# A post-LayerNorm transformer block with ternary feed-forward weights: byte-pair stores from SyncE, Wo staged through SBUF, slots laid out anew, paired LayerNorm sums

## The edit

Each pair of quantized tiles goes into one int8 buffer of 128 x 2048, as 64, 0 or -64, whose bits read as FP8 are 2, 0 and -2; SyncE stores the pair. The factor 2 is taken back by 0.25 in the normalized x and 0.5 in b1. Wo, cast DRAM to DRAM by GpSimd's queue before, is loaded by SyncE, cast by GpSimd into the same two buffers and stored by SyncE. The sums of x and of x squared become one item: 64 columns of ones each, side by side in one bank. The slots of the held Q projections, `wo` of block 0, the second threshold and the later items move.

```diff
-THR1_AT, THR2_AT = 18, 40
+THR1_AT, THR2_AT = 18, 42
-ROOM = (2.6, 3.8, 1.3)
+ROOM = (2.0, 2.0, 0.4)
...
     held = q_items(4, 1) + q_items(5, 1)
-    for n, slot in enumerate((25, 25, 25, 26, 26, 26, 27, 27)):
-        fill[slot].append(("wo", 0, n))
-    fill[28] += held[0:2]
-    fill[29] += held[2:4] + [("st1", 0, 0), ("st1", 0, 1)]
-    fill[30] += held[4:6]
-    fill[31] += held[6:8]
-    spread(fill, 32, 2, f1_items(0))
+    spread(fill, 24, 2.0, wo_items(0))
+    for n in range(4):
+        fill[17 + n] += held[2 * n:2 * n + 2]
+    fill[28] += [("st1", 0, 0)]
+    spread(fill, 32, 2.0, f1_items(0))
...
-    spread(fill, 67, 3.3,
+    spread(fill, 66, 3.5,
...
-    spread(fill, 89, 4, late)
+    spread(fill, 87, 4.0, late)
...
-    pack(3, [("gamma", i, 0) for i in range(2, 32)])
+    pack(3, [("gamma", i, 0) for i in range(2, 32)], 2.0)
...
-        pack(THR1_AT + 1 + n * 2 // 3, [("gamma", i, 0)], 1.3)
+        aux[THR1_AT + 1 + int(n * 0.717)].append(("gamma", i, 0))
...
-QUANT_AT = [at + 1.5 + n * 0.63 for at in (THR1_AT, THR2_AT) for n in range(32)]
+QUANT_AT = [at + 1.0 + n * 0.68 for at in (THR1_AT, THR2_AT) for n in range(32)]
...
-STAGE_KEY = {("x", 3): 1.5, ("x", 4): 4.5, ("x", 5): 8.5}
+STAGE_KEY = {("x", 3): -1.0, ("x", 4): 5.5, ("x", 5): 11.0}
+STAGE_KEY.update({("wo", hc): 13.6 + 0.01 * hc for hc in range(DCH)})
...
-        qout = [sb(f"qout{i}", [128, 1024], BF16) for i in range(NQO)]
+        qout = [sb(f"qout{i}", [128, 2048], I8) for i in range(NQO)]
...
             def quant_load(i):
...
+                if i < 3:
+                    wo_store(DCH - 3 + i)
+                elif i >= 4 and i % 2 == 0:
+                    quant_store(i // 2 - 2)
+
+            def wo_store(hc):
+                sync.wait_ge(sem["stg"], WO_STAGE + hc + 1)
+                sync.dma_start(wob[hc], qout[hc % NQO][:, :].bitcast(BF16)).then_inc(sem[f"qout{hc % NQO}"], 16)
+
+            def quant_store(j):
+                sync.wait_ge(sem["q2cmp"], 2 * j + 2)
+                sync.dma_start((w1q if j < 16 else w2q)[j % 16], qout[j % NQO][:, :].bitcast(FP8)
+                               ).then_inc(sem[f"qout{j % NQO}"], 16)
...
-            for hc in range(DCH):
-                gpsimd.wait_ge(sem["q1red"], 25 + hc)
-                gpsimd.dma_start(wob[hc], woP[hc]).then_inc(sem["wos"], 16)
...
             def ternary(i):
                 gpsimd.wait_ge(sem["qb"], i + 1)
-                if i >= NQO:
-                    gpsimd.wait_ge(sem[f"qout{i % NQO}"], 16 * (i // NQO))
-                gpsimd.tensor_scalar(qout[i % NQO][:, :], qld[(NSTAGE + i) % 3][:, :], -ROUND, 1.0, ALU.add, ALU.mult
+                j = i // 2
+                if i % 2 == 0:
+                    gpsimd.wait_ge(sem[f"qout{j % NQO}"], 16 * ((DCH + j) // NQO))
+                gpsimd.tensor_scalar(qout[j % NQO][:, (i % 2) * 1024:(i % 2 + 1) * 1024], qld[(NSTAGE + i) % 3][:, :], -ROUND, 64.0, ALU.add, ALU.mult
                                      ).then_inc(sem["q2cmp"], 1)
...
-            def quant_store(i):
-                gpsimd.wait_ge(sem["q2cmp"], i + 1)
-                dst = (w1q if i < 32 else w2q)[(i % 32) // 2][:, (i % 2) * 1024:(i % 2 + 1) * 1024]
-                gpsimd.dma_start(dst, qout[i % NQO][:, :]).then_inc(sem[f"qout{i % NQO}"], 16)
...
+                    tensor.matmul(out[0:64, :], ones_bf[:, :], x, start=(dc == 0), stop=(dc == DCH - 1),
+                                  tile_position=(0, 0))
+                    if kind == "st1":
+                        tensor.wait_ge(sem["sq1"], DCH * k + dc + 1)
+                    mm = tensor.matmul(out[64:128, :], ones_bf[:, :], sq[:, c],
+                                       start=(dc == 0), stop=(dc == DCH - 1), tile_position=(0, 64))
                 mm.then_inc(sem["g"], 1)
...
-                cut = 4 if c in SQRT_AT else 2
+                cut = 3 if c in SQRT_AT else 2
...
-                vector.tensor_tensor(QT_r[:, k, dc, :], xk[:, c], rstd1[:, :], ALU.mult
-                                     ).then_inc(sem["x2b"], 1)
+                vector.scalar_tensor_tensor(QT_r[:, k, dc, :], xk[:, c], 0.25, rstd1[:, :], ALU.mult, ALU.mult
+                                            ).then_inc(sem["x2b"], 1)
...
+                    vector.tensor_single_scalar(mean[0:64, :], src[0:64, :], 1.0 / DM, ALU.mult)
+                    vector.tensor_single_scalar(mean[64:128, :], src[0:64, :], 1.0 / DM, ALU.mult
+                                                ).then_inc(sem["mean"], 1)
...
+                    vector.scalar_tensor_tensor(var_sb[0:64, :], src[64:128, :], 1.0 / DM, var_sb[0:64, :],
+                                                ALU.mult, ALU.subtract)
+                    vector.scalar_tensor_tensor(var_sb[64:128, :], src[64:128, :], 1.0 / DM,
+                                                var_sb[64:128, :], ALU.mult, ALU.subtract
+                                                ).then_inc(sem["gd"], 1)
```

More of the change, by code:

```diff
@@ L11 @@
 FP8 = mybir.dt.float8e4
+I8 = mybir.dt.int8
 AF = mybir.ActivationFunctionType
@@ L142, in plan @@
         first += wo_items(1)[3 * dc - 3:3 * dc] + f2_items(0, dc, dc + 1)
-    first += f2_items(0, 4, 5) + [("st1", 1, 0), ("st1", 1, 1)] + f2_items(0, 5, 8)
+    first += f2_items(0, 4, 5) + [("st1", 1, 0)] + f2_items(0, 5, 8)
     spread(fill, 48, 2.1, first, (58, 62))
-    spread(fill, 67, 3.3,
-           f1_items(1)[:6] + [("st2", 0, 0), ("st2", 0, 1)] + f1_items(1)[6:]
+    spread(fill, 66, 3.5,
+           f1_items(1)[:6] + [("st2", 0, 0)] + f1_items(1)[6:]
            + f2_items(1, 0, 1) + wo_items(2) + f2_items(1, 1, 4)
-           + [("st1", 2, 0), ("st1", 2, 1)] + f2_items(1, 4, 8), (81, 85))
-    late = (f1_items(2)[:6] + [("st2", 1, 0), ("st2", 1, 1)] + f1_items(2)[6:]
+           + [("st1", 2, 0)] + f2_items(1, 4, 8), (81, 85))
+    late = (f1_items(2)[:6] + [("st2", 1, 0)] + f1_items(2)[6:]
             + f2_items(2, 0, 1) + wo_items(3) + f2_items(2, 1, 4)
-            + [("st1", 3, 0), ("st1", 3, 1)] + f2_items(2, 4, 8)
-            + f1_items(3)[:6] + [("st2", 2, 0), ("st2", 2, 1)] + f1_items(3)[6:]
-            + f2_items(3, 0, 8) + [("st2", 3, 0), ("st2", 3, 1)])
-    spread(fill, 89, 4, late)
+            + [("st1", 3, 0)] + f2_items(2, 4, 8)
+            + f1_items(3)[:6] + [("st2", 2, 0)] + f1_items(3)[6:]
+            + f2_items(3, 0, 8) + [("st2", 3, 0)])
+    spread(fill, 87, 4.0, late)
     where = {item: c for c in range(NSLOT) for item in fill[c]}
@@ L177, in plan @@
             square_at[c + 1] = [(k, dc) for dc in range(DCH)]
-        c = where[("st1", k, 1)]
+        c = where[("st1", k, 0)]
         if k == 0:
@@ L187, in plan @@
             pack(where[("f1", k, 0)], [("scale1", k, dc) for dc in range(DCH)])
-        c = where[("st2", k, 1)] + (1 if k < 3 else 0)
+        c = where[("st2", k, 0)] + (1 if k < 3 else 0)
         sqrt_at[c] = SQRT_OF[("st2", k)]
@@ L265, in sync_order @@
         loads.append((AUX_AT[("gamma", i - 4, 0)] + 0.6 if i >= 4 else -1, "gamma", i, 0))
-        loads.append((QUANT_AT[i - 3] if i >= 3 else 12 + i, "quant", i, 0))
+        loads.append((QUANT_AT[i - 3] if i >= 3 else 14 + i, "quant", i, 0))
     for (kind, k, t), m in TILES.items():
@@ L273, in sync_order @@
         loads.append((STAGE_KEY.get((kind, k), -2 + 0.01 * n) + 0.8 * h * ((kind, k) in STAGE_KEY), "stage", n + 3, 0))
+    loads += [(QUANT_AT[62] + 0.01, "store", 30, 0), (QUANT_AT[63] + 0.7, "store", 31, 0)]
     loads.append((AUX_AT[("gamma", NPASS - 1, 0)] + 1, "x", 1, 0))
@@ L280 @@
          + [("x", 0, h) for h in range(4)] + [("wk", 1, 0)] + [("wq", 1, h) for h in range(4)]
-         + [("x", cb, h) for cb in (3, 4, 5) for h in range(4)])
+         + [("x", cb, h) for cb in (3, 4, 5) for h in range(4)] + [("wo", hc, 0) for hc in range(DCH)])
 NSTAGE = len(STAGE)
 STAGE_DONE = {(kind, k): max(n for n, t in enumerate(STAGE) if t[:2] == (kind, k)) + 1 for kind, k, _ in STAGE}
-STAGE_KEY = {("x", 3): 1.5, ("x", 4): 4.5, ("x", 5): 8.5}
-SEMS = ("consts", "xf0", "xf1", "xf2", "xf3", "wqc", "stg", "xcast", "q0", "q0a", "q0d", "lds", "vrl", "bl", "wos",
+STAGE_KEY = {("x", 3): -1.0, ("x", 4): 5.5, ("x", 5): 11.0}
+STAGE_KEY.update({("wo", hc): 13.6 + 0.01 * hc for hc in range(DCH)})
+WO_STAGE = NSTAGE - DCH
+SEMS = ("consts", "xf0", "xf1", "xf2", "xf3", "wqc", "stg", "xcast", "q0", "q0a", "q0d", "lds", "vrl", "bl", "bh",
         "qin0", "qin1", "qin2", "qin3", "q1red", "gpart", "thr", "vch",
@@ L323, in build_nc @@
         b2_sb = sb("b2_sb", [128, DCH], F32)
-        ones_bf = sb("ones_bf", [128, 128], BF16)
+        ones_bf = sb("ones_bf", [128, 64], BF16)
         ones_f32 = sb("ones_f32", [128, 128], F32)
@@ L393, in load_tile @@
                 if kind == "wo" and k == 0:
-                    sync.wait_ge(sem["wos"], 16 * DCH)
+                    sync.wait_ge(sem[f"qout{t % NQO}"], 16 * (t // NQO + 1))
                 if kind == "wo":
@@ L399, in load_tile @@
                     if k == 0:
```

(72 more changed lines are left out.)

## The computation

```
# attention: 16 query heads, 4 key/value heads, head size 64, window 1024
scores = 30 * tanh((q @ k.T / 8) / 30)
p = softmax(where((j <= i) & (j > i - 1024), scores, -1e30))
x = layernorm(x + (p @ v) @ Wo.T)
# feed-forward, d_ff = 4096, weights quantized on the chip
quantize(W) = clip(round(W / (mean(abs(W)) + 1e-5)), -1, 1)
x = layernorm(x + relu(x @ quantize(W1).T + b1) @ quantize(W2).T + b2)
```

## The kernel as it stood

| what | value |
|---|---|
| time, median of 3 (lowest to highest) | 1014.65 us (1010.88 to 1103.46) |
| the profiled execution, its own time | 1014.21 us |
| span of its slowest core (all: 998.5 to 1012.7) | 1012.7 us |
| TensorE busy | 881.0 us (87%) |
| ScalarE busy | 621.7 us (61%) |
| DVE busy | 516.1 us (51%) |
| GpSimd busy | 434.0 us (43%) |
| largest shares of the chain that ended last | PE 48%, ACT 19%, DVE 14%, issue 9%, DMA 8% |

### One profiled run, no edit

How to read it: one execution, slowest core, us unless ns; L and a number is a source line. 1 busy time by engine, 2 the same in 40 slices (tenths; PEclk the granted TensorE clock), 3 DMA queues, 4 the chain that set the end, 5 groups by cost and what they waited for, 6 DMA issues and landing times.

```text
span 1012.7 us, 18750 instructions; the slowest of 8 cores (998.5 to 1012.7 us)
## 1 busy us (share of the span) xinstructions
PE 881.0 (87%) x6692; PEld 374.9 (37%) x6692; DVE 516.1 (51%) x635; ACT 621.7 (61%) x489; POOL 434.0 (43%) x404
## 2 busy tenths in 40 slices
PE   3797977977597799998789998999999999999993
PEld 1343433323133344443233333334434444444441
DVE  1156865777975754555673322426624344642126
ACT  0399998966677699998777877768677110011000
POOL 2422114788937499999350160006206104517002
PEclk9899999989789899999899999999999999999997
DMA  8889699999438987886111133311211642224212
GB/s 225 223 256 317 226 263 213 283 266 284 114 114 260 331 220 197 237 228 164 33 42 43 45 133 131 89 43 51 65 53 54 219 123 64 84 62 145 85 42 84
DMA packets 58954, 154.69 MB, mean 153 GB/s; under 512 B 7024, under 2 KB 15472, under 8 KB 57968
## 3 DMA queue, kind: packets, MB, share of 16 engines
q1 hardware_dynamic: 48384, 135.65, 42.6%
q0 software_dynamic: 9904, 16.78, 8.4%
q10 hardware_dynamic: 576, 1.05, 0.3%
HBM read 138.78 MB, written 18.87 MB: 156 GB/s over the span
## 4 chain that ended last, share of the span: by engine, by line
PE 48%; ACT 19%; DVE 14%; issue 9%; DMA 8%; SPq 1%; POOL 1%; DVEq 0%; ACTq 0%; POOLq 0%
PE gps L714 17%; PE gps L700 14%; ACT Pst L868 10%; ACT Tst L850 7%; PE gps L668 4%; PE spsP L759 4%; PE pvO L789 4%; DVE QT L964 3%; PE gps L689 2%; DVE den_sb L894 2%; DMA qin<-w1P 2%; DVE var_sb L1043 2%; DMA qld<-wkP 2%; PE pvD L796 2%; DMA w1q<-qout 2%
## 5 line engine op out<-in xcount | busy, mean ns | idle before, releaser
L850 ACT ACTIVATE Tst<-spsP 128x1024 f32<-128x1024 f32 x288 | 278.4, 1023 | 84.5 <-PE spsP L759 64.2
L868 ACT ACTIVATE Pst<-Tst,cm 128x3072 bf16<-128x3072 f32 x96 | 274.0, 2854 | 12.6 <-ACT Tst L850 0.9
L700 PE MATMUL gps<-QT,ring 128*128 128x512 bf16 x1024 | 238.2, 388 | 19.7 <-DVE hT L1018 10.1
L714 PE MATMUL gps<-hT,ring 128*128 128x512 bf16 x1024 | 230.5, 382 | 6.3 <-DVE hT L1018 2.6
L759 PE MATMUL spsP<-QT,KT 64*64 64x512 bf16 x1152 | 112.2, 398 | 51.4 <-ACT Tst L850 44.9
L700 PEld LDWEIGHTS gps<-QT,ring 128*128 128x128 fp8e4 x1024 | 97.8, 99 | 153.7 <-issue 48.3
L714 PEld LDWEIGHTS gps<-hT,ring 128*128 128x128 fp8e4 x1024 | 97.5, 98 | 134.1 <-issue 23.6
L1018 DVE TENSOR_SCALAR hT<-gps,b_sb 128x512 bf16<-128x512 f32 x77 | 57.0, 748 | 156.3 <-PE gps L700 155.9
L833 ACT ACTIVATE hT<-gps,b_sb 128x512 bf16<-128x512 f32 x51 | 34.9, 685 | 119.8 <-PE gps L700 119.8
L789 PE MATMUL pvO<-Pst,Vv 128*32 128x512 bf16 x1152 | 104.1, 392 | 5.1 <-DVE QT L898 5.1
L513 POOL TENSOR_SCALAR qld<-qld,lim,nlim 128x1024 f32<-128x1024 f32 x64 | 80.2, 1254 | 38.0 <-DMA qld<-w1P 25.5
(11 more groups left out here) (81 smaller groups left out, 755.9 us busy)
## 6 DMA issues: line engine op xcount, KB each, us to landing
qin<-w1P SPq DMA_DIRECT2D x32, 512.0 KB, 7.1
qld<-w1P SPq DMA_DIRECT2D x32, 512.0 KB, 5.3
qin<-w2P SPq DMA_DIRECT2D x32, 512.0 KB, 7.5
ring<-w1q SPq DMA_DIRECT2D x64, 256.0 KB, 2.6
qld<-w2P SPq DMA_DIRECT2D x32, 512.0 KB, 4.8
ring<-w2q SPq DMA_DIRECT2D x64, 256.0 KB, 2.8
qld<-xP SPq DMA_DIRECT2D x20, 512.0 KB, 7.2
ring<-wob SPq DMA_DIRECT2D x32, 256.0 KB, 5.3
```

What stands on the lines that cost most here:

```text
L700: mm = tensor.matmul(out[:, :], weight(tile, (fc % 2) * 8 + dc), QT_r[:, k, dc, :], start=(dc == 0), stop=(dc == DCH - 1))
L714: mm = tensor.matmul(out[:, :], weight(tile, fc % 16), hT[:, fc * 512:(fc + 1) * 512], start=(fc == 0), stop=(fc == NFC - 1))
L850: scalar.activation(Tst[:, (T % 3) * 1024:(T % 3 + 1) * 1024], spsP[T % 2][:, :], AF.Tanh, scale=1.0 / 240.0).then_inc(sem["tanh"], 1)
L868: scalar.activation(Pst[c % 2][:, :], Tst[:, :], AF.Exp, bias=cm30[:, :], scale=30.0).then_inc(sem["expd"], 1)
```

## Expected

Between 200 and 350 us hand-overs, not TensorE or ScalarE, were taken to bound the kernel; after 500 us TensorE. 1014.65 − 22 (hand-overs) − 11 (sums) gave about 982 us, 80% range 963 to 1004.

## On the chip

The kernel now needs 4.3% less time.

The changed kernel takes 969.48 us (median of 4 runs, 967.62 to 970.03). The kernel before took 1012.84 us beside it. The ratio is 0.9567, with a 95% interval of 0.954 to 0.9594: faster by 43 us. The forecast was 982 us, range 963 to 1004.

What follows compares the result with a forecast made beforehand.

Steps and rivals of the forecast that it cites:

- The step on how the stores help: Between 200 and 350 us: two quantized-W1 stores, with SyncE's queue holding W2's mean loads behind them, give 15.9 us.
- The term for 200 to 350 us: Of about 38 us of lost ScalarE pace, 22 us won net: 15.9 from stores, some 6 around the first LayerNorm.
- The held projections: Eight Q projections moved to slots 17 to 20: about 12 us of TensorE time there, fewer waits between LayerNorm steps.
- The sums: Eight LayerNorm sums paired in column halves: 14 us won, nearly all on TensorE's path, some 3 us given back on DVE.
- The feared loss: Projections in slots 17 to 20 and SyncE's stores delay mean loads; W2 threshold slips 30 us or more: about 1030 us.

## Looking back

### Why the prediction was right, and where a step of it was not

**The sum and the direction held.** The forecast was 982 us (963 to 1004) with 0.70 for faster by over 2%. The kernel took 969.48 us against 1012.84, ratio 0.9567 (0.954 to 0.9594).

**The main cause is GpSimd's release from the stores.** Put into the kernel before alone, the int8 pair buffers stored by SyncE made it 20 us faster (993.53 us, ratio 0.9802, 0.9755 to 0.985). Taken out of the changed kernel alone, they cost 25 of its 43 us (999.02 us, ratio 0.9813, 0.9747 to 0.988). Two things in the traces go with it. GpSimd is done earlier: a tile shrinks from 3.88 us to 3.27, the 0.59 us of the issue, and on one core block 1's centering begins 21 us earlier, 4.6 us behind the mean that it waits for instead of 16.7. And DVE is held up less: in slots 46 to 68 its same instructions take 81.0 us instead of 101.9, while its idle wait for GpSimd was only 4.0 us even with the old stores. Each of the three kernels whose GpSimd issues the stores has 3 to 11 instructions of DVE over 2.5 us on every core, reciprocals aside; the five others have none. The buffers, the conversion and the issuing engine changed together, so which of them frees DVE was not separated.

**The step on how the stores help failed.** The prediction put all of it, 15.9 us, into the chain around 302 to 320 us: two store waits, behind which SyncE's queue held the loads for W2's mean. With the old stores put back alone, these slots (36 to 46) took 60.2 us against 60.1: nothing returned. Whether they stall went with the slot of W2's threshold. In the four kernels with it at slot 42 they took 60.1 or 60.2 us; in the four with it at slot 40, 62.7 to 76.0. Among the latter the stores are worth 3.5 us (66.2 against 62.7) and 4.3 us (76.0 against 71.7). The larger loss from the old stores stood in slots 46 to 68, 173.4 us against 155.6, where DVE's instructions lasted longer and GpSimd's late finish delayed block 1's centering. In the kernel before, on the core read here, GpSimd's last store and the mean came together (479.9 and 479.7 us), so its chain did not show a wait for GpSimd there. With the old stores and all else new, slot 46 begins 22 us sooner than in the kernel before, and 17.8 us went back there. That the stores as a whole came out near the size forecast for the wrong place is in part luck.

**The term for 200 to 350 us was too small.** It was 22 us, held down by the argument that the DMA engines, 0.96 and 0.89 busy on either side, don't allow much more. Slots 16 to 46 won 30.6 us (231.9 to 201.3, mean of the cores). The argument overlooked the stretch between the two: at 250 to 300 us the traffic was 122 GB/s with a share of 0.45, and afterwards it is 260 GB/s with 0.77. There was room in that stretch.

**The held projections: right in kind.** The prediction gave about 12 us as their price at slots 17 to 20, and some 6 us as what the new slots win in all. Slots 16 to 26 grew by 9.9 us. With the old slots put back alone the kernel took 986.27 us, 13 us more by the ratios (0.9694, 0.9629 to 0.9759): slots 26 to 36 took 88.4 us against 69.3, and slots 16 to 26 gave 5.5 us back. Some 6.5 us of that is a wait for the staged Wo in slot 25, which only this kernel has (12.6 us there, against 6.1 in the kernel before); about 7 us are left, an estimate near the forecast. In slots 26 to 36 TensorE's projections waited for banks that DVE frees in order, between its steps of LayerNorm (3.9 us for one of them on the core read).

**The sums: right for one sum, measured by half for the whole.** Forecast were 14 us for the eight sums, nearly all on TensorE's path, less 3 for DVE. A sum shrank from 3.7 to 2.0 us. With the pairing half undone (2.8 us a sum) the kernel took 5.9 us more from slot 46 on, 0.8 for each of the seven sums there, so they lie on the path. From slot 46 on the changed kernel won 11.8 us, and 7 times 1.7 is 12, but this match proves little: with only the stores changed, the kernel before already won 7.5 us there (633.8 to 626.3). The 3 us for DVE were not measured.

**The feared loss did not come.** Stores in SyncE's in-order queue and projections in slots 17 to 20 were to delay the threshold of W2. It lies two slots later now, and slots 36 to 46 run at nearly the undisturbed pace, 60.1 us. Put back to slot 40 alone it cost 4 us by the ratios, which the intervals don't settle, and 2.6 us in those slots.

**What stays open.** Slots 36 to 46 took 76.0 us before. The old threshold brings back 2.6 us, with the old stores 6.1, and the kernel before with new stores still takes 71.7. The old slots alone bring back none. So the stall comes with the early threshold, and most of its size needs something else of the old order of slots and loads; which part of it was not separated. The parts also overlap, so their single costs are not to be added up: the old stores and threshold together cost 28 us by the ratios, the stores alone 25. What the earlier slots of the last items and Wo's new way through SBUF bring was not measured by itself.

### What to carry to other kernels

An engine that is half idle over the whole run can still own a deadline: look up what its in-order program does next, and compare when it gets there with when the others need it. A fixed issue of 0.6 us a tile, on an engine with 64 tiles to go, is such a deadline: here its move, with the conversion and the waits that went with it, was worth 20 to 25 us. An engine that is held up inside an instruction counts as busy, not as waiting, so compare the durations of the same instructions in both traces, and not only the waits. A speed-up of one stage pays only if the stages that must meet it come forward too, so check the next meeting point before trusting a gain read from one stretch. When a bus looks full, look for the stretch in which it is not.

### What the runs showed of the hardware

DVE's cast of 128x512 f32 to bf16 took 1.13 us in the changed kernel, and 7.63 us at the same place with the old stores, beside a GpSimd that worked without gaps. DVE's product of two SBUF tiles took 10.25 us in the kernel before, where GpSimd's centering had begun 0.15 us earlier, instead of 1.16 us in the changed kernel. Such a start is not enough by itself: with the threshold back at slot 40 and SyncE storing, the centering began 0.1 us ahead of the same product on all eight cores, and it took 1.73 us. One instruction of GpSimd lasts 1.0 to 1.5 us there, a store issue 0.6, so DVE was held through several in a row, and only in kernels whose GpSimd issued the stores. The Trainium skill, "SBUF — State Buffer", section "Who interferes with whom", says of DVE in its two-port modes that whoever issues first gets the ports shared with GpSimd for the whole instruction, and the other blocks. The direction agrees with the cast; by that rule alone one would expect the wait to end with GpSimd's one instruction, and the cast here lasted through about seven.

The order of matmuls alone did not make two column halves take turns: with eight for one half issued ahead of eight for the other, the second group started 0.6 us before the last of the first, and the sixteen took 2.8 us, between 2.0 side by side and 3.7 at full width.
